# Cross attention with exact-split matmuls: the work before the first attention tiles reordered

### Which function is being tuned?

```python
x_q = jnp.einsum('oc,bcn->bno', w_qk, y)
x_k = jnp.einsum('oc,bcn->bon', w_qk, x)
x_v = jnp.einsum('oc,bcn->bon', w_v, x) + b_v[None, :, None]
energy = jnp.einsum('bnc,bcm->bnm', x_q, x_k)
attention = jax.nn.softmax(energy, axis=-1)
attention = attention / (1e-07 + attention.sum(axis=1, keepdims=True))
x_r = jnp.einsum('bcn,bnm->bcm', x_v, attention)
x_r = jax.nn.relu(jnp.einsum('oc,bcn->bon', w_t, x - x_r) + b_t[None, :, None])
return x + x_r
```

### What was edited?

- G x of batch 0 starts with the matmuls that use x_hi, as each half of x_hi is there; the eight that use x_lo come behind all of these. Five matmuls on zeros (KEEP) are put between G and G x.
- Three of the four sums of y for batch 0 move from GpSimd to VectorE, and so does the low part of T_1 and T_2N. ScalarE takes the y_hi tiles at other places.
- H is negated and split directly from PSUM, without the copy hnT in SBUF; the split of wtT moves into the second pair of batch 0.
- z of batch 0 is written to the banks of pv instead of row_b and row_a, and its two halves stand inside the first pair (very_first_pair), with their high and low parts made by ScalarE and VectorE in that pair.
- The order of products in the first pair is p1, p2, p5, p6, half of z, p7, p3, p4, half of z.

```diff
 WARM = 4
+KEEP = 5
 DMA = 16
...
         wtT_sb = res[:, 1, 0:KT * C].rearrange("p (k c) -> p k c", k=KT)
-        hnT = res[:, 1, KT * C:2 * KT * C].rearrange("p (k c) -> p k c", k=KT)
...
         setup_mm, setup_dve = sem("setup_mm"), sem("setup_dve")
+        setup_y = sem("setup_y")
...
             x_low(0, 0, 0)
-            y_sums(0)
+            pool.wait_ge(y_in, 3 * DMA)
+            nc.gpsimd.tensor_tensor(y_raw[:, 6, :], y_raw[:, 0, :], y_raw[:, 1, :], ALU.add).then_inc(summed, 1)
             y_low(0, 0)
             t_three(0)
-            t_low(0, 0)
+            pool.wait_ge(t_lo_done, 1)
             t_low(0, 1)
...
                 nc.scalar.activation(gx_hi[:, B_11, :], row_b[:, left], ACT.Copy).then_inc(gx_hi_done, 1)
+                if first:
+                    y_high(0, 0, first=True)
                 act.wait_ge(g_done, 4 * b + 3)
...
-            def z_high(b, h):
+            def z_high(b, h, first=False):
                 act.wait_ge(z_done, 2 * b + h + 1)
-                src = (row_b, row_a)[h]
+                src = pv[:, h, :] if first else (row_b, row_a)[h][:, :]
                 nc.scalar.activation(z_hi[:, h * NP:(h + 1) * NP, :],
-                                     src[:, :].rearrange("p (t o) -> p t o", t=NP), ACT.Copy).then_inc(z_hi_done, 1)
+                                     src.rearrange("p (t o) -> p t o", t=NP), ACT.Copy).then_inc(z_hi_done, 1)
...
                 copy_e(b, t)
+                if t == 0 and first:
+                    y_high(0, 2, first=True)
+                    z_high(0, 0, first=True)
                 if t > 0:
...
                 copy_b(b, t, 2, EV_U3, 1.0)
+                if t == 0 and first:
+                    y_high(0, 3, first=True)
+                    act.wait_ge(setup_dve, 7)
                 if t < 2:
...
                 exponent(b, t, 1)
+                if t == 0 and first:
+                    z_high(0, 1, first=True)
                 p_high(b, t, 0, first)
...
                 x_high(0, 0, kt, early=True)
-            for t in range(1):
-                y_high(0, t, first=True)
             gx_high(0, first=True)
             t_high(0, 0)
+            y_high(0, 1, first=True)
             t_high(0, 1)
-            for t in range(1, NP):
-                y_high(0, t, first=True)
-            z_high(0, 0)
-            z_high(0, 1)
-            act.wait_ge(setup_dve, 7)
             run_batches(act, lambda b: batch(b, 0, first=True), lambda b: batch(b, 1), batch,
...
                 rows = slice(h * NP, (h + 1) * NP)
-                src = (row_b, row_a)[h]
-                nc.vector.tensor_tensor(z_lo[:, rows, :], src[:, :].rearrange("p (t o) -> p t o", t=NP),
+                src = (row_b, row_a)[h][:, :] if b > 0 else pv[:, h, :]
+                nc.vector.tensor_tensor(z_lo[:, rows, :], src.rearrange("p (t o) -> p t o", t=NP),
                                         z_hi[:, rows, :].bitcast(FP32), ALU.subtract).then_inc(z_lo_done, 1)
...
                 energy_out(b, t, 1)
+                if t == 0 and b == 0:
+                    z_low(0, 0)
+                if t == 1 and b == 0:
+                    setup(nc.vector.tensor_copy(wtT_hi[:, :, :], wtT_sb))
+                    setup(nc.vector.tensor_tensor(wtT_lo[:, :, :], wtT_sb, wtT_hi[:, :, :].bitcast(FP32),
+                                                  ALU.subtract))
                 row_inverse(b, t, 0)
                 column_sum(b, t, 0)
+                if t == 0 and b == 0:
+                    z_low(0, 1)
                 if t == 0 and b > 0:
...
                                     x_hi[0][:, KT - 1, :].bitcast(FP32), ALU.subtract).then_inc(x_lo_done, 1)
+            dve.wait_ge(y_in, 3 * DMA)
+            nc.vector.tensor_tensor(y_raw[:, 4, :], y_raw[:, 0, :], y_raw[:, 3, :], ALU.add).then_inc(setup_y, 1)
+            dve.wait_ge(setup_y, 1)
+            nc.vector.tensor_tensor(y_raw[:, 5, :], y_raw[:, 4, :], y_raw[:, 1, :], ALU.add).then_inc(setup_y, 1)
+            dve.wait_ge(setup_y, 2)
+            nc.vector.tensor_tensor(y_raw[:, 7, :], y_raw[:, 5, :], y_raw[:, 2, :], ALU.add).then_inc(summed, 3)
             gx_parts(0)
+            dve.wait_ge(t_hi_done, 1)
+            nc.vector.tensor_tensor(gx_lo[:, 3:5, :], t_raw[:, 0:2, :], gx_hi[:, 3:5, :].bitcast(FP32),
+                                    ALU.subtract).then_inc(t_lo_done, 1)
             dve.wait_ge(setup_mm, 2)
...
             wb_ps = pv[:, 1, 0:KT]
-            setup(nc.vector.tensor_scalar(hnT, h_ps, -1.0, None, ALU.mult))
-            setup(nc.vector.tensor_copy(hnT_hi[:, :, :], hnT))
-            setup(nc.vector.tensor_tensor(hnT_lo[:, :, :], hnT, hnT_hi[:, :, :].bitcast(FP32), ALU.subtract))
-            setup(nc.vector.tensor_scalar(eps_wb[:, :], wb_ps, EPS, None, ALU.mult))
+            setup(nc.vector.tensor_scalar(hnT_hi[:, :, :], h_ps, -1.0, None, ALU.mult))
+            setup(nc.vector.scalar_tensor_tensor(out=hnT_lo[:, :, :], in0=h_ps, scalar=-1.0,
+                                                 in1=hnT_hi[:, :, :].bitcast(FP32), op0=ALU.mult, op1=ALU.subtract))
             dve.wait_ge(weights_in, 4 * DMA)
...
             setup(nc.vector.tensor_scalar(neg_bias[:, :], bias[:, :], -1.0, None, ALU.mult))
-            setup(nc.vector.tensor_copy(wtT_hi[:, :, :], wtT_sb))
-            setup(nc.vector.tensor_tensor(wtT_lo[:, :, :], wtT_sb, wtT_hi[:, :, :].bitcast(FP32), ALU.subtract))
-            z_low(0, 0)
-            z_low(0, 1)
+            setup(nc.vector.tensor_scalar(eps_wb[:, :], wb_ps, EPS, None, ALU.mult))
             for b in range(B):
...
-            def p1(b, t):
+            def p1(b, t, first=False):
                 pe.wait_ge(y_lo_done, NP * b + t + 1)
                 if t == 0:
-                    pe.wait_ge(gx_lo_done, 3 * b + 1)
-                    pe.wait_ge(z_lo_done, 2 * b + 1)
+                    pe.wait_ge(gx_lo_done, 3 * b + (3 if first else 1))
+                    if not first:
+                        pe.wait_ge(z_lo_done, 2 * b + 1)
                 else:
...
-            def p5(b, t):
-                if t == 0:
+            def p5(b, t, first=False):
+                if t == 0 and first:
+                    pe.wait_ge(t_lo_done, 1)
+                elif t == 0:
                     pe.wait_ge(z_lo_done, 2 * b + 2)
...
+            g_blocks = ((0, 0, bank_c), (0, 1, bank_b), (1, 1, bank_a), (1, 0, bank_e))
+
             def g_block(par, k):
-                half, h, dst = ((0, 0, bank_c), (0, 1, bank_b), (1, 1, bank_a), (1, 0, bank_e))[k]
+                half, h, dst = g_blocks[k]
                 for kt in range(KT):
...
-            def z_half(par, h):
-                dst = (row_b, row_a)[h]
+            def z_half(par, h, first=False):
+                dst = pv[:, h, :] if first else (row_b, row_a)[h][:, :]
                 for i in range(NP):
...
                 for mt in range(KT):
-                    if t + r + n == 0 and not first:
+                    if t + r + n == 0 and first:
+                        pe.wait_ge(z_lo_done, mt + 1)
+                    elif t + r + n == 0:
                         pe.wait_ge(out_ready, KT * (b - 1) + mt + 1)
...
-            def first_pair(b, par, first=False):
+            def very_first_pair():
+                p1(0, 0, first=True)
+                p2(0, 0)
+                p5(0, 0, first=True)
+                p6(0, 0)
+                pe.wait_ge(setup_dve, 4)
+                z_half(0, 0, first=True)
+                p7(0, 0)
+                p3(0, 0).then_inc(row_a_done, 1)
+                p4(0, 0)
+                pe.wait_ge(setup_dve, 7)
+                z_half(0, 1, first=True)
+
+            def first_pair(b, par):
                 p1(b, 0)
-                if not first:
-                    w_half(b - 1, 1 - par, 0)
+                w_half(b - 1, 1 - par, 0)
                 p6(b, 0)
                 p5(b, 0)
-                if not first:
-                    w_half(b - 1, 1 - par, 1)
+                w_half(b - 1, 1 - par, 1)
                 p7(b, 0)
...
                 p4(b, 0)
-                if not first:
-                    w_half(b - 1, 1 - par, 2)
-                    w_half(b - 1, 1 - par, 3)
+                w_half(b - 1, 1 - par, 2)
+                w_half(b - 1, 1 - par, 3)
...
             def batch(b, par, first=False, last=False):
-                first_pair(b, par, first)
+                if first:
+                    very_first_pair()
+                else:
+                    first_pair(b, par)
                 for t in range(1, NP):
...
             last.then_inc(setup_mm, 1)
+            for _ in range(KEEP):
+                nc.tensor.matmul(pv[:, 1, BANK:BANK + C], zeros[:, 0:P], zeros[:, :], start=True, stop=True)
             pe.wait_ge(setup_dve, 2)
+            for kt in range(KT):
+                pe.wait_ge(x_hi_done, kt + 1)
+                for half, h, dst in g_blocks:
+                    for n, g in enumerate((g_hi, g_lo)):
```

(14 more changed lines are left out.)

### Where does the old version spend its time?

One profiled execution on the slowest core, in us unless ns is written; L12 is line 12 of the kernel. 1 busy time (PEld: TensorE's weight loads), 2 busy tenths in 40 slices (PEclk: granted clock), 3 DMA queues, 4 the chain that ended last, 5 costly groups with the idle time before them and its releaser, 6 DMA issues.

```text
span 1950.6 us, 26266 instructions
## 1 busy us (share of the span) xinstructions
PE 1894.3 (97%) x8928; PEld 1558.6 (80%) x8928; DVE 1502.3 (77%) x1836; ACT 1307.8 (67%) x1793; POOL 812.7 (42%) x424
## 2 busy tenths in 40 slices
PE   6999999999999999999999999999999999999998
PEld 5878888878888788887788887888878888878886
DVE  5787777877777877778777787777787777877776
ACT  4677666776666766667766667666677666676664
POOL 6534444433445344444344453444433444433430
PEclk8999999999999999999999999999999999999999
DMA  2011111111111111101111111111011111111100
GB/s 103 23 65 44 66 65 34 52 43 65 65 52 34 59 49 65 65 25 61 43 65 65 43 43 48 59 65 65 22 65 43 65 65 43 43 43 65 65 22 22
DMA packets 33657, 101.91 MB, mean 52 GB/s; under 512 B 4176, under 2 KB 4944, under 8 KB 33616
## 3 DMA queue, kind: packets, MB, share of 16 engines
q1 hardware_dynamic: 33072, 101.46, 14.9%
q10 hardware_dynamic: 544, 0.00, 0.0%
HBM read 67.90 MB, written 33.55 MB: 52 GB/s over the span
## 4 chain that ended last, share of the span: by engine, by line
PE 93%; issue 3%; ACT 2%; DVE 1%; DMA 0%; ACTq 0%; SPq 0%; DVEq 0%
PE pv L624 36%; PE row_b L539 18%; PE row_a L539 11%; PE pv L602 9%; PE row_b L594 5%; PE row_a L594 5%; PE row_b L585 5%; PE row_a L585 5%; ACT ev L284 1%; DVE res L470 0%; ACT p_hi L301 0%; DMA x_sb<-x 0%; DVE row_inv L419 0%; PE row_a L631 0%; DVE hnT_lo L515 0%
## 5 line engine op out<-in xcount | busy, mean ns | idle before, releaser
L194 POOL TENSOR_TENSOR y_lo<-y_raw,y_hi 128x896 fp32r<-128x896 f32 x128 | 307.0, 2399 | 978.5 <-ACT y_hi L256 978.5
L293 ACT ACTIVATE p_sb<-p_sb,neg_max 128x1024 f32<-128x1024 f32 x256 | 294.4, 1153 | 70.0 <-DVE neg_max L411 70.0
L429 DVE SCALAR_TENSOR_TENSOR colsum<-p_sb,row_inv,colsum 128x1024 f32<-128x1024 f32 x224 | 334.8, 1495 | 8.2 <-DVE row_inv L419 0.4
L284 ACT ACTIVATE ev<-row_b 128x512 f32<-128x512 f32 x384 | 228.1, 594 | 163.5 <-PE row_b L539 163.5
L301 ACT ACTIVATE p_hi<-p_sb,row_inv 128x1024 fp32r<-128x1024 f32 x256 | 293.2, 1146 | 62.6 <-PE pv L624 57.0
L436 DVE SCALAR_TENSOR_TENSOR p_lo<-p_sb,row_inv,p_hi 128x1024 fp32r<-128x1024 f32 x256 | 316.9, 1279 | 0.0
L411 DVE CUSTOM_DVE_ANT_0 p_sb<-row_a,ev 128x1024 f32<-128x1024 f32 x128 | 156.8, 1225 | 207.0 <-PE row_a L539 207.0
L624 PE MATMUL pv<-p_hi,z_hi 128*128 128x512 f32 x1024 | 275.8, 391 | 0.0
L624 PE MATMUL pv<-p_hi,z_lo 128*128 128x512 f32 x1024 | 274.2, 389 | 0.0
L624 PE MATMUL pv<-p_lo,z_hi 128*128 128x512 f32 x1024 | 273.7, 389 | 0.0
L539 PE MATMUL row_b<-gx_hi,y_hi 128*128 128x512 f32 x512 | 210.4, 411 | 37.4 <-ACT ev L284 35.4
(11 more groups left out here) (99 smaller groups left out, 3643.2 us busy)
## 6 DMA issues: line engine op xcount, KB each, us to landing
x_sb<-x SPq DMA_DIRECT2D x64, 512.0 KB, 4.0
out<-res SPq DMA_DIRECT2D x64, 512.0 KB, 2.9
y_raw<-y SPq DMA_DIRECT2D x64, 256.0 KB, 3.7
y_raw<-y SPq DMA_DIRECT2D x32, 512.0 KB, 3.8
res<-w_qk SPq DMA_DIRECT2D x1, 256.0 KB, 3.8
res<-w_t_T SPq DMA_DIRECT2D x1, 256.0 KB, 7.0
res<-w_v SPq DMA_DIRECT2D x1, 256.0 KB, 7.0
bv_sb<-b_v ACTq DMA_DIRECT2D x1, 1.0 KB, 4.0
```

What stands on the lines that cost most here:

```text
L194: nc.gpsimd.tensor_tensor(y_lo[:, :, cols], y_raw[:, 1:8, cols], y_hi[:, :, cols].bitcast(FP32), ALU.subtract).then_inc(y_lo_done, 1)
L284: nc.scalar.activation(ev[:, to, :], bank_b, ACT.Copy, scale=scale).then_inc(b_copied, 1)
L293: nc.scalar.activation(p_sb[r][:, :], p_sb[r][:, :], ACT.Exp, scale=-1.0, bias=neg_max[:, j:j + 1], accum_out=row_sum[:, j:j + 1]).then_in ...
L429: nc.vector.scalar_tensor_tensor(out=colsum[:, :], in0=p_sb[r][:, :], scalar=inv, in1=colsum[:, :], op0=ALU.mult, op1=ALU.add).then_inc(ac ...
```

### How long did it take before?

| | us |
|---|---|
| median of 3 runs | 1953.07 (1952.18 to 1953.61) |
| the profiled execution: its time, its span | 1952.44, 1950.6 |
| TensorE busy over the span | 1894.3 (97%) |
| VectorE, ScalarE, GpSimd busy | 1502.3 (77%), 1307.8 (67%), 812.7 (42%) |

### What did the forecast say?

TensorE, 97% busy, was taken as the bound, with start-up losses added whole to the end: 1953.07 - 13.5 (p6 of the second pair earlier) + 1.9 (given back) = 1941.5 us, range 1938.5 to 1946.

### Faster or slower?

Change in run time: -0.35%.

| | before | changed |
|---|---|---|
| median, us | 1951.97 (6 runs, 1950.22 to 1953.61) | 1945.51 (6 runs, 1944.45 to 1947.13) |
| ratio | | 0.9965, 95% interval 0.9955 to 0.9976 |
| profiled execution: time, span | 1952.44, 1950.6 | 1945.72, 1943.9 |
| TensorE busy | 1894.3 (97%) | 1895.6 (98%) |

The change makes the kernel 6.5 us faster (0.35%). The prediction's 1941.5 us was a gain of 11.6 on 1953.07, the median of the three runs then known. The measured time lies in its range of 1938.5 to 1946, 0.5 us from the slower end.

A forecast was written before the change was run, and what follows sets the result against it.

The forecast's parts named there:

- The direction: Whole kernel: the change makes it faster, chance 0.94, against 0.04 for the same and 0.02 for slower.
- the start counts whole: Start of the kernel: a chain across engines, and what TensorE loses there is added whole to the end.
- The prediction listed the split as one step among several: Split of H before z: loses its copy and slow SBUF operations (hnT_lo 2.71 us), ready near 21 us; no separate gain given.
- the placing of z: z inside the first pair: first half delays p7 by about 2.8 us, second lies beneath energy_out and the exponentials.
- G x's start: G x of batch 0, begun with x_hi and filler: start near 9, end near 14.3 if the clock stays up, 4 us less.
- p6 of the second pair: Mark at 47.00 us, behind which TensorE hardly waits: forecast near 33.5, so 13.5 us less.
- energy_out of the first pair: Step between the first products and the exponentials: forecast near 25.1 us, 40.73 before.
- The clock: A part of z or p1 at the lower clock: 0.5 us or more given back.
- wtT's split: Now in VectorE's second pair, where GpSimd sums y: about 1.2 us given back on TensorE.

### Why the time fell by 6.5 us, and why the predicted 11.6 was too much

**The direction, and that the start counts whole, were right.** The prediction said that TensorE is busy almost all the time behind the first pairs, so that what the start of the kernel loses is added whole to the end. The end work of batch 0 starts 7.3 us earlier (86.54 against 93.83). From there to the last matmuls both kernels take the same, 1844.03 and 1844.08 us, and these last matmuls and what follows took 0.6 us more in the profiled execution of the change (13.33 against 12.69), so its span is 6.7 us shorter. Not nearly all of TensorE's idle time lies in the start, though: before, it was 15.6 us in the first 60, 33 spread over the batches, and 7.7 in the last 51. Only the first fell, to 7.3.

**The main cause of the gain is the split of H.** Before, H was copied out of PSUM, then split by two VectorE operations on SBUF beside a busy GpSimd; the three ended at 26.5 us, and TensorE stood 5.71 us before z. Split straight from PSUM it is two operations of 0.68 and 0.69 us. This part alone, made on the kernel before, gives 3.8 us (1947.56 against 1951.34, ratio 0.9980, interval 0.9971 to 0.9989). With both large parts of the change undone, z inside the first pair and the early start of G x, the kernel still was 4.8 us faster than before (0.9975, interval 0.9965 to 0.9986). By the start of batch 0's end work, of the 7.3 us the split of H alone gives 3.2, the other small parts with it 1.8 more, and the two large parts on top of these the last 2.3. The prediction listed the split as one step among several and took the placing of z and G x's start as the bulk.

**G x's start was read rightly and valued wrongly.** The prediction put its end at 14.3 us, 4 us earlier, and p1 near 18; the last block of G x ended at 14.5, and p1 started at 18.29. But with the old order of G x put back the kernel took 1945.57 us, no more than the change's 1945.51, and in a kernel without ScalarE's wait (below) it took 1942.53 against 1942.44. With the old order the lower clock (a matmul every 0.43 us instead of 0.23) fell on G x instead of on p1, p2 and p5, which left 0.48 of 2.05 us at p6 of the first pair.

**The step that failed: p6 of the second pair as the mark behind which TensorE "hardly waits".** It was forecast at 33.5 us, 13.5 earlier, and came at 35.40, 11.60 us earlier than before. Up to there the mechanism held, and 1.9 us were missed: energy_out of the first pair, forecast at 25.1, came at 27.29, most of it by the clock, since p1, p2 and p5 took 3.73 us at the lower clock, against 2.16 at the full clock with G x in the old order. But TensorE then waited again, 2.20 us before p6 of the third pair, where the gain had shrunk to 7.71 us. From one p6 to the next it was 10.40 us before and 14.29 in the changed kernel. Taken one after the other, the 3.9 us more are made up of this:

- 1.6 us are ScalarE's wait for batch 1. The prediction followed the work of batch 0 only. ScalarE's queue, in order, holds the first y_hi of batch 1 in the second pair of batch 0, and its data come by another path: last y_lo of batch 0, load of y (on the chain from 31.30, 4.31 us), four GpSimd sums. That path ended at 45.39 before and 42.17 in the changed kernel, only 3.2 us earlier, while the queue got there more than 10 us earlier (37.56 against 48.49). ScalarE stood 4.64 us. With that one y_hi moved behind the two p_hi the stretch took 12.71 us, and the kernel 1942.44.
- 0.7 us are the lower clock behind p6 of the second pair. With matmuls on zeros in TensorE's idle times, too, the stretch took 12.00 us, and the kernel 1941.15.
- The last 1.6 us are still there in that kernel. Its trace points to two things, which no run took away: in the second pair ScalarE waited 1.08 us for VectorE's row_inv, which stands behind the split of wtT, and the moved y_hi (0.93 us) stands ahead of a copy that TensorE waits for.

With z put ahead of p1 again ScalarE had no wait at that y_hi, and one p6 followed the other in 10.40 us. So although p6 of the second pair came 6.25 us later, that of the third came only 2.36 later, and the ratio was the same 0.9965: most of what the most visible part of the change wins was gone one pair later.

**The clock was under-priced.** The prediction's sum gives back 1.9 us, 1.2 for wtT's split and so 0.7 for the clock. The granted clock fell to 0.58 in the three us around p1 to p5 and to 0.75 in the six behind p6 of the second pair, each time after TensorE had idled (1.30 and 2.59 us). Matmuls on zeros in those two places held it at 1.00. Together with the moved y_hi they made the stretch from p1 to the end work of batch 0 3.8 us shorter (64.42 against 68.25), 2.2 of it theirs.

**wtT's split was priced at 1.2 us and costs nothing in the changed kernel, where another wait covers it.** There it took 0.73 and 0.69 us instead of 2.28 and 2.48, as GpSimd was idle for most of it, and it lay beside the exponentials. Put into the prologue instead it made nothing faster (1947.52 us). Once the wait at y_hi was away, ScalarE waited 1.08 and 1.29 us behind it in two kernels, about the price that the prediction named.

**The time came nearer than the gain.** The gain was forecast 5.1 us too large (11.6 against 6.5), the time only 4.0 too small, because the median of the kernel before came out at 1951.97 with more runs, not at 1953.07. With the same gain on 1953.07 the time would be 1946.6, outside the range of 1938.5 to 1946: that it lies inside is luck.

**What stays open.** The exact share of each part: intervals of about 0.1% each way are 2 us, and the marks of single executions shift by up to 1 us with the first loads. How much the changed kernel would lose with the old split of H put back wasn't run; the 3.8 us are those of the split made alone. Also, of the 3.1 us that the moved y_hi gave, only about 1.6 lie where it acts; another 3 us between the two profiled executions lie in the last matmuls, at the lower clock in one and the full clock in the other, though both idled 3.28 us before them. Why is not known, nor whether the other runs of the moved kernel, all within 0.9 us of each other, ended the same way.

### What carries over to other kernels?

When a start-up chain is shortened, list for every in-order queue the next instruction whose data come by another path (the next batch's load and what prepares it), and compare that path's end before the change with the queue's new arrival: the slack of a few us that such a path has in the profile before can be used up without any sign of it there. Look first for short chains of small operations that the busiest engine waits for, like a copy before a split; here one such edit brought 3.8 us, and the two large reorderings together 1.7 by the medians (6.5 - 4.8), 2.3 by the start of batch 0's end work. Undo each part of a compound change by itself and several at once, since parts that hide behind the same wait all look free one at a time, as the split of wtT did here.

### What did the hardware show?

- VectorE's operations on SBUF alone slowed beside GpSimd, those with an operand in PSUM did not. In the kernel before, hnT_hi (cast from SBUF) took 1.53 us and hnT_lo 2.71 us; the new form with an operand in PSUM took 0.68 and 0.69 us at the same size, while GpSimd ran gx_lo on SBUF in both. A cast of the same size from SBUF to SBUF, wtT_hi, took 2.28 us beside GpSimd in the kernel before and 0.42 with GpSimd idle in the kernel with y_hi moved. The Trainium skill, page "SBUF — State Buffer", section "Who interferes with whom", says that a VectorE instruction with two SBUF inputs contends with a GpSimd instruction that reads SBUF, and that one with at most one SBUF input outside the two-port modes doesn't. The traces agree: hnT_lo with two SBUF inputs took 2.71 us, and the form with one PSUM and one SBUF input took 0.69 us beside a running GpSimd.
- Whether an idle time is followed by the lower clock is not settled by its length. The same 2.59 us before p6 of the second pair was followed by matmuls every 0.43 us in the changed kernel, and by matmuls every 0.23 us with G x in the old order. After the same 3.28 us before the last matmuls one kernel ran them every 0.43 us, another every 0.23, which is 3 us of the span. Filled idle times were followed by the full clock in the one kernel that had them filled.
